# A fused attention, expert and recurrent kernel: second batch of variances moved between two scalings, routing packed into fewer slots, expert biases behind the third expert

## The edit

In slot SOFT the transposes of the second batch of variances move between the broadcasts of the first two scale factors, and VectorE's evaluation of them between the first two scalings. The eleven parts of the routing move from two per slot (slots 9 to 14) to slots 9, 9, 9, 10, 10, 10, 11, 12, 12, 12, 12, and the gate transposes and the experts' slots move with them. The sum behind the second probability is written to PSUM, not to SBUF. The matmul of the expert biases stands behind the third expert, not ahead of the first. The doubled spreading matmuls keep their slots 8 to 14.

```diff
-        LOGIT, G_COPY, G_TURN = 5, 14, 15
-        ROUTE_SLOTS = [9 + part // 2 for part in range(11)]
-        XG = [16, 17, 18, 19, 20, 21, 22, 23]
+        BIAS_BEHIND = 2
+        LOGIT, G_COPY, G_TURN = 5, 12, 13
+        ROUTE_SLOTS = [9, 9, 9, 10, 10, 10, 11, 12, 12, 12, 12]
+        XG = [15, 16, 17, 19, 20, 21, 22, 24]
...
                     if e == 0:
                         pe.wait_ge(S["gT_ready"], i + 1)
-                        pe.matmul(psA[:, 1, :], eb[:], gT[:], start=True, stop=False)
-                    pe.matmul(psA[:, 1, :], ew[:, e, :], xg[:, e % 2, :], start=False, stop=e == EXPERTS - 1)\
+                    pe.matmul(psA[:, 1, :], ew[:, e, :], xg[:, e % 2, :], start=e == 0, stop=e == EXPERTS - 1)\
                         .then_inc(S["moe_mm"], 1)
+                    if e == BIAS_BEHIND:
+                        pe.matmul(psA[:, 1, :], eb[:], gT[:], start=False, stop=False)
...
-                            e_spread(o + AHEAD, 2 if 8 <= o < G_TURN else 1)
+                            e_spread(o + AHEAD, 2 if 8 <= o < 15 else 1)
...
                         if main:
                             rs_spread(i, 0, front)
+                            turn_var(i, 1)
                             rs_spread(i, 1, front)
                         if front:
                             turn_scores(m)
                         if main:
                             project(i, WINS - 1)
-                            turn_var(i, 1)
...
-                    ve.tensor_scalar(top[:, 5, :], top[:, 3, :], 1.0, None, ALU.add).then_inc(S["route_step"], 1)
+                    ve.tensor_scalar(psI[:, :, 1], top[:, 3, :], 1.0, None, ALU.add).then_inc(S["route_step"], 1)
...
-                    ve.reciprocal(psI[:, :, 0], top[:, 5, :]).then_inc(S["route_step"], 1)
+                    ve.reciprocal(psI[:, :, 0], psI[:, :, 1]).then_inc(S["route_step"], 1)
...
                         if main:
                             window_std(i, 0)
+                            vary_part(i, 1)
                             window_std(i, 1)
                         if front:
                             soft_shift(m)
                         if main:
-                            vary_part(i, 1)
                             vary_part(i, 2)
```

## The computation

```python
# layer 0
x = x + L0_conv(_ln_c(x), ...)       # 3x3 windows: LN, qkv, softmax(q k) v, proj, LN, scatter-add
t = t + L0_ffn(_ln_t(t), ...)        # the part with the routing:
    router_probs = softmax(x @ router_w + router_b)
    top_p, top_i = top_k(router_probs, 2)
    top_p = top_p / sum(top_p)
    expert_out = einsum('bnd,edc->bnec', x, expert_w) + expert_b
    out = einsum('bnk,bnkc->bnc', top_p, take_along_axis(expert_out, top_i))
# layer 1
x = x + L1_conv(_ln_c(x), weight)    # 21 convolutions over channels, folded into one matrix here
t = t + L1_ffn(_ln_t(t), ...)        # batch norm, then y = sigmoid(wx_t + y @ V.T) over 4096 steps
```

## Baseline

| | |
|---|---|
| Time, median of 3 runs | 7989.44 us (7980.4 to 7993.47) |
| Profiled execution | 7994.31 us, span 7992.6 us |
| TensorE matmul (PE) busy | 7175.3 us (90%) |
| VectorE (DVE) busy | 4747.1 us (59%) |
| GpSimd (POOL) busy | 3579.4 us (45%) |
| ScalarE (ACT) busy | 2344.5 us (29%) |
| L545, the powers of the variances, on GpSimd | 433.3 us busy in 192 |
| L1345, attention weights times V, on VectorE | 848.1 us busy in 1280 |
| L780, the experts' products, on TensorE | 533.5 us busy in 1024 |

### Profiler output for the unedited kernel

How to read it: one execution, slowest core, us unless ns; L and a number is a source line. 1 busy time by engine, 2 the same in 40 slices (tenths; PEclk the granted TensorE clock), 3 DMA queues, 4 the chain that set the end, 5 groups by cost and what they waited for, 6 DMA issues and landing times.

```text
span 7992.6 us, 170010 instructions
## 1 busy us (share of the span) xinstructions
PE 7175.3 (90%) x61196; PEld 3601.6 (45%) x61901; DVE 4747.1 (59%) x8044; ACT 2344.5 (29%) x6594; POOL 3579.4 (45%) x2669
## 2 busy tenths in 40 slices
PE   6899999998999899899899989899899999999998
PEld 3444444444444444444444444444444444444444
DVE  5888888888888888888888888888400000000000
ACT  1222222322222232222223222222233333333333
POOL 4665666566566656666665666566200000000000
PEclk8999999999999999999999999999899999999999
DMA  0000000000000000000000000000000000000000
GB/s 14 13 12 18 12 12 12 18 12 12 17 13 12 12 18 12 12 17 13 12 12 18 12 12 17 13 12 12 19 21 24 24 21 21 24 24 21 24 24 18
DMA packets 149313, 128.85 MB, mean 16 GB/s; under 512 B 16024, under 2 KB 116512, under 8 KB 149280
## 3 DMA queue, kind: packets, MB, share of 16 engines
q1 hardware_dynamic: 149280, 128.43, 5.2%
HBM read 78.07 MB, written 50.33 MB: 16 GB/s over the span
## 4 chain that ended last, share of the span: by engine, by line
issue 37%; PE 29%; DVE 17%; POOL 13%; DMA 2%; DVEq 0%; POOLq 0%; ACT 0%; SPq 0%; ACTq 0%
POOL prod_p L497 7%; PE ps L559 6%; POOL rsy L545 5%; PE ps L780 4%; PE ps L731 4%; PE ps L852 3%; DVE prod_d L1110 2%; DMA out<-hs 2%; PE ps L617 1%; DVE win L1226 1%; POOL hs L364 1%; PE ps L565 1%; DVE win L1354 1%; PE ps L600 1%; PE ps L606 1%
## 5 line engine op out<-in xcount | busy, mean ns | idle before, releaser
L497 POOL TENSOR_TENSOR prod_p<-q,k_pad 128x512 f32<-128x512 f32 x768 | 1172.0, 1559 | 484.1 <-DVE win L1230 474.5
L294 DVE TENSOR_SCALAR ps<-hs,tiny 128x256 f32<-128x256 f32 x128 | 93.7, 733 | 2117.4 <-ACT hs L348 2113.9
L336 PE MATMUL ps<-spread,ident_b 128*128 128x512 bf16 x3415 | 1327.5, 390 | 0.2 <-issue 0.2
L328 PE MATMUL ps<-hs,v_rec 128*32 128x8 f32 x32768 | 1017.9, 186 | 211.6 <-ACT hs L348 208.9
L348 ACT ACTIVATE hs<-ps 128x8 f32<-128x8 f32 x4096 | 728.3, 178 | 1518.4 <-PE ps L328 1518.4
L328 PEld LDWEIGHTS ps<-hs,v_rec 128*32 128x32 f32 x32768 | 644.8, 108 | 1115.3 <-ACT hs L348 1114.9
L364 POOL TENSOR_TENSOR hs<-hs 128x256 f32<-128x256 f32 x128 | 109.6, 856 | 2136.6 <-ACT hs L348 2136.6
L1345 DVE TENSOR_TENSOR ev<-ps,v_pad 128x512 f32<-128x512 f32 x1280 | 848.1, 685 | 83.0 <-PE ps L731 78.7
L731 PE MATMUL ps<-eT,spread 120*128 120x512 bf16 x2048 | 673.4, 413 | 125.5 <-DVE win L1345 105.8
L507 POOL TENSOR_TENSOR hs_a<-ev 128x512 f32<-128x512 f32 x192 | 244.0, 1271 | 863.3 <-DVE ev L1345 863.3
L545 POOL TENSOR_TENSOR rsy<-vary,minus_half 128x16 f32<-128x16 f32 (+1 forms) x192 | 433.3, 2269 | 426.8 <-DVE vary L1180 426.8
(11 more groups left out here) (218 smaller groups left out, 11501.3 us busy)
## 6 DMA issues: line engine op xcount, KB each, us to landing
xh<-x_halo SPq DMA_DIRECT2D x64, 384.0 KB, 3.3
xres<-x_halo SPq DMA_DIRECT2D x64, 256.0 KB, 3.4
xb_scratch<-xb SPq DMA_DIRECT2D x64, 256.0 KB, 3.6
wx_scratch<-wx SPq DMA_DIRECT2D x64, 256.0 KB, 2.0
hs<-wx_scratch SPq DMA_DIRECT2D x32, 512.0 KB, 3.9
hs<-xb_scratch SPq DMA_DIRECT2D x32, 512.0 KB, 4.3
out<-hs SPq DMA_DIRECT2D x32, 512.0 KB, 5.0
ok<-valid SPq DMA_DIRECT2D x64, 20.0 KB, 1.7
```

What stands on the lines that cost most here:

```text
L328: m = pe.matmul(psZ[32 * g:32 * g + 32, h, IMGS * j:IMGS * (j + 1)], v_rec[:, 32 * g:32 * g + 32], prev, start=False, stop=True, skip_grou ...
L336: pe.matmul(ps[:, 7, :], ident_b[:], spread[:, 0:4, :], start=True, stop=True, skip_group_check=True)
L497: pl.tensor_tensor(rows(prod_p[:, n % POOL_RING, :]), rows(q[:]), head_shift(k_pad, SEQ[BY_POOL[n]]), ALU.mult).then_inc(S["prod_pool"], 1)
```

## Expected

It took both changed places as serial stretches of the 64-round main loop, so savings come off the end: 1.3 us (softmax slot) plus 2.0 us (routing) is 3.3 us, times 64 is 211 us, hence 7780 us, range 7725 to 7860.

## Measured

The kernel now needs 1.8% less time.

The changed kernel took 7846.40 us (7843.30 to 7851.72), against 7988.11 us before in the same series: a ratio of 0.9821, 95% interval [0.9807, 0.9835], or 142 us less. The forecast was 7780 us, so two thirds of the expected gain arrived.

The account below looks back on a forecast made before the run.

Parts of the forecast that it names:

- The softmax slot: Writing the second batch's variances after the first scaling starts GpSimd's powers earlier; VectorE's mask can start about 1.3 us earlier a round.
- The operation of 1.19 us: Routing: tiny 128x4 SBUF-to-SBUF operation (L1283); a PSUM target, like L1180's 0.16 us, should save about 1.0 us.
- Denser routing: Routing done by slot 12; gate transposes fill TensorE's idle time before the K projection, about 0.9 us more; routing 2.0 net.
- 1.0 and 0.9 less 0.2: Routing terms a round: PSUM target 1.0 us, gate transposes in idle time 0.9 us, some 0.2 us given back.
- The bias product: TensorE's matmul of expert biases, 1.12 us for two passes, claimed only moved.
- The losing side: Moved transposes delay score transposes about 0.4 us, denser routing TensorE's awaited products as much; nothing saved: 8040 us; slower 0.03.
- Per-round gain times 64: Main loop's two serial stretches: 3.3 us saved a round, times 64 rounds, is 211 us.

## Looking back

### Why the prediction was right in direction and a third too large

The main cause of the gain: two delays on VectorE's serial path through a round went, and a round of the usual length fell from 87.12 to 85.09 us. The first was the wait for GpSimd's powers: writing the second batch's variances earlier nets 0.93 us (with that part alone the round took 86.19 us and the kernel 7950.70 us, against 7993.66 in that series). The second lay in the routing: VectorE reached its row sum (the addition of two rows of column sums, 128x1536) 0.96 us after GpSimd's last column sum had ended. That nets 1.10 us, of which 1.03 come with the PSUM target alone (round of 86.09 us, 7914.32 us in all). The denser slots, with the bias product moved, bring it without that target: the changed kernel with the sum in SBUF again took 7844.05 us, against 7846.40. So either of the two is nearly enough.

- *The softmax slot frees about 1.3 us a round, since the powers on GpSimd gate VectorE's mask of the last scale factors.* Right: the mask of the second batch came 1.31 us earlier beyond what the routing had brought. The second power started 0.08 us behind the variances' write, and the third one then waited 1.17 us for its own, as forecast. Not forecast: 0.38 us of it is lost before the batch statistics, since TensorE had only 0.80 us of idle time in that stretch and now has none (busy 12.29 of 12.29 us).
- *The operation of 1.19 us falls to about 0.16 in PSUM.* Right: 0.15 us. Before, it began at 3004.50 and ended at 3005.69, and GpSimd's column sum that had begun at 3004.40 ended at 3005.66. With the target back in SBUF on the changed kernel it took 0.44 us and ended 0.02 us behind another of GpSimd's sums: this too was a wait for GpSimd, shown as work.
- *Denser routing lets the gate transposes fill TensorE's idle time, about 2.0 us net for the routing.* The terms given, 1.0 and 0.9 less 0.2, add up to 1.7, not 2.0; with 1.7 the sum would have been 3.0 us a round, 192 us, about 7797 us. The start of the row sum bore out the larger figure, 2.22 us earlier. As a gain of the round it failed. This is the step that was wrong: it carried the earlier end of the mixing slots straight to the end of the round and left out GpSimd, which runs its column sums in the same slots at its own pace (one starts every 1.23 us). Its last sum ends near 30.4 us into the round, before and after. VectorE's row sum, with both inputs in SBUF, took 1.75 us when it started behind that end and 2.87 us when it started 1.26 us ahead of it: 1.12 us given back, though it needs nothing of that last sum. With GpSimd's last sum cut to 8 pixels, which leaves work out, the row sum took 1.80 us, the round 84.04 us and the kernel 7769.23 us, close to the forecast 7780. With the sum behind the second probability written to SBUF again on the changed kernel, the chain got 0.29 us longer and the time stayed, 7844.05 us. Which engine waits hung on hundredths of a microsecond: in two rounds of the run with the short sum the row sum began 0.01 us ahead, took 1.75 us, and GpSimd's 8 pixels took 1.80 us in place of 0.2. Whether the changed kernel would keep the 1.12 us with a row sum that starts a little earlier was not tried.

  The Trainium skill has this in "SBUF — State Buffer", section "Who interferes with whom": a VectorE instruction with two SBUF inputs contends with a GpSimd instruction that reads SBUF, and issue order decides which of the two waits. The traces agree: the row sum took 2.87 us beside GpSimd's column sum and 1.75 us without, and it was GpSimd that waited where the row sum began first.
- *The bias product is only moved.* Its 1.12 us is unchanged. It now stands between the third and the fourth expert; no run put it back alone, so what the move by itself is worth is open.
- *The losing side: the score path delayed by some 0.4 us, and the products that TensorE waits for by as much.* The first delay came (the subtraction of the maximum started 0.36 us later in the round with the softmax part alone), and that round was 0.93 us shorter all the same. The second did not: TensorE's wait for those products ahead of the K projection fell from 1.65 to 1.04 us.
- *Per-round gain times 64.* The forecast of 3.3 us a round was 1.3 too high, 2.0 measured. It was partly made up by luck, by something not in the sum: rounds that are longer than usual, with the granted clock at 0.50 for some microseconds, had a surplus of 36.4 us over 62 rounds before and 15.8 after, 20.5 us of the 142. Without that the time would have been near 7867 us (an estimate, 7846.40 and 20.5), above the forecast's upper end of 7860.

### What to carry to other kernels

Where two engines walk through the same slots at different paces, a shorter chain on one may be worth its time only up to the point at which it meets the other, as here, where 2.22 us at the row sum left 1.10 us in the round: read the other engine's end in the same round before multiplying by the number of rounds. An operation with both inputs in SBUF that gets longer in the new trace with its shape unchanged (here from 1.75 to 2.87 us) may be a wait in disguise, for this wait counted as busy time; look at what GpSimd does at its start. A cheap change that removes one such wait (here one target in PSUM) may bring nearly all that a rearrangement brings.

### What the runs showed of the hardware

The granted clock followed the arrangement more than the amount of work. With the softmax part alone, TensorE's work unchanged, the clock fell in the stretch behind the routing, about 16 us into the round, in nearly every second round, and the surplus of the longer rounds grew from 36.4 to 51.0 us. In the changed kernel, and in the kernel with the PSUM target alone, no round has a fall at that place.

What a fall cost is not told by the mean clock. In the changed kernel roughly every ninth round had one at the start of the window stage: 0.50, that is 1.2 of 2.4 GHz, from 34 to 41 us into the round. It began while TensorE stood 2.92 us for VectorE, as it does there in the rounds without a fall. That round took 87.02 us where its neighbours took 85.1. Yet the round right behind it, with falls from 8 to 12 and from 36 to 39 us and the same mean clock of 0.96, took 85.11 us, and 40 of the 62 rounds had a fall somewhere. Why the long ones come when they do stays open.
